# Early products by tile at later pivots, transposes of x between pivots, split weights in pieces, and attention work moved between engines

## What was changed

The products of the condition go from iterations 4, 5, 7 and 8 to 9, 10, 12 and 13, and the loops are turned: first the main part of all four column tiles, then the rest of all four. The exponential starts at iteration 20 with four parts an iteration. The nine groups of transposes of x go between pivots, every third from 36 on, through one PSUM bank. GpSimd takes the rests of the weights in the same pieces as ScalarE's rounding, between its additions. In the first attention GpSimd weights 12 of the 16 keys and VectorE 4; the exponentials lie beside the products, so that TensorE sums them as well; ScalarE does the modulation; statistics are stored for two samples at a time. In the second attention a copy of VectorE goes ahead. In the first two MLPs the transposes follow the second product, and the variance is done for four samples at once.

```diff
-                FIRST = 14
+                FIRST = 20
                 UNITS = 2 * (4 + DOUBLINGS)
                 sc_of = (sc_a, sc_b)
                 pair_of = (pair45, pair67)
@@ -212,15 +212,17 @@
 
                 parts, todo = [[] for _ in range(R + LAG + 1)], [(u, q) for u in range(UNITS) for q in range(HALF)]
                 for i in range(FIRST, R + LAG):
-                    for _ in range(4 if i % 2 else 3):
+                    for _ in range(4):
...
+                turn_at = {36 + 3 * g: g for g in range(9)}
...
+                for l, pieces in enumerate((1, 2, 4)):
+                    wide = SPLIT_W[l] // pieces
+                    copied += [(l, which, slice(n * wide, (n + 1) * wide)) for which in range(2) for n in range(pieces)]
+                copy_at = dict(enumerate(copied, 40))
...
+                        def low_part(n):
+                            l, which, cols = copied[n]
+                            high = (w_hi, w_st)[which][l][:, cols]
+                            pool.wait_ge(hi_done, n + 1)
+                            nc.gpsimd.tensor_tensor((w_lo, w_st)[which][l][:, cols], w_raw[l][:, which, cols], high, ALU.subtract).then_inc(lo_done, 1)
...
+                            if k == 1:
+                                pool.wait_ge(x_in, 16)
+                                nc.gpsimd.tensor_copy(x_tail[:, :, :], x_all[:, :, P:D]).then_inc(xtail_done, 1)
...
+                                if k:
+                                    low_part(2 * (k - 1) + h)
+                        for n in range(2 * (DOUBLINGS - 2), len(copied)):
+                            low_part(n)
...
+                        def untangle(g):
+                            act.wait_ge(xt_mm, g + 1)
+                            src = bank[1][:, :].rearrange("p (s c) -> p s c", c=T)
+                            nc.scalar.copy(xt_main[:, 4 * g:4 * g + 4, :] if g < 8 else xt_tail[:, :, :], src).then_inc(xt_ev, 1)
...
+                            if i in turn_at:
+                                untangle(turn_at[i])
...
-                            if i in (4, 5):
-                                if i == 4:
+                            if i in (9, 10):
+                                x = i - 9
+                                if i == 9:
                                     pe.wait_ge(sc_done, 2)
                                     pe.wait_ge(skew_in, 32)
-                                for n in range(4):
-                                    cols = slice((4 * (i - 4) + n) * 512, (4 * (i - 4) + n + 1) * 512)
-                                    dst = pair45[n * B:(n + 1) * B, (i - 4) * 512:(i - 3) * 512]
-                                    nc.tensor.matmul(dst, sc0[:, :], sk0[:, cols], start=True, stop=False)
-                                    mm = nc.tensor.matmul(dst, sc1[:, :], sk1[:, cols], start=False, stop=True)
+                                for k, (sc, sk) in enumerate(((sc0, sk0), (sc1, sk1))):
+                                    for n in range(4):
+                                        cols = slice((4 * x + n) * 512, (4 * x + n + 1) * 512)
+                                        mm = nc.tensor.matmul(pair45[n * B:(n + 1) * B, x * 512:(x + 1) * 512], sc[:, :], sk[:, cols], start=k == 0, stop=k == 1)
                                 mm.then_inc(raw_mm, 1)
-                            if i in (7, 8):
-                                if i == 7:
+                            if i in (12, 13):
+                                x = i - 12
+                                if i == 12:
                                     pe.wait_ge(ada_in, 32)
-                                for n in range((4, 2)[i - 7]):
-                                    l, half = (4 * (i - 7) + n) // 2, n % 2
-                                    dst = bank[i - 1][n * B:(n + 1) * B, 0:3 * D]
-                                    cols = slice(half * 3 * D, (half + 1) * 3 * D)
-                                    nc.tensor.matmul(dst, sc0[:, :], ada0[:, l, cols], start=True, stop=False)
-                                    mm = nc.tensor.matmul(dst, sc1[:, :], ada1[:, l, cols], start=False, stop=True)
+                                for k, (sc, wa) in enumerate(((sc0, ada0), (sc1, ada1))):
+                                    for n in range((4, 2)[x]):
+                                        l, half = (4 * x + n) // 2, n % 2
+                                        mm = nc.tensor.matmul(bank[6 + x][n * B:(n + 1) * B, 0:3 * D], sc[:, :], wa[:, l, half * 3 * D:(half + 1) * 3 * D], start=k == 0, stop=k == 1)
                                 mm.then_inc(ada_mm, 1)
...
-                            if i == 11:
+                            if i == 15:
...
+                        def turned(g):
+
+                            if g == 0:
+                                pe.wait_ge(x_in, 16)
+                            if g:
+                                pe.wait_ge(xt_ev, g)
+                            if g == 8:
+                                pe.wait_ge(xtail_done, 1)
+                            for s in range(4):
+                                src = x_all[:, 4 * g + s, 0:P] if g < 8 else x_tail[:, 8 * s:8 * s + 8, :].rearrange("p b f -> p (b f)")
+                                mm = nc.tensor.transpose(bank[1][:, s * T:(s + 1) * T], src, ident[:, :])
+                            mm.then_inc(xt_mm, 1)
...
-                                    nc.tensor.matmul(bank[k % 2][0:R, 0:R + 1], pick, am[:, k:k + R + 1], start=True, stop=True).then_inc(a_row, 1)
+                                    nc.tensor.matmul(bank[0][0:R, 0:R + 1], pick, am[:, k:k + R + 1], start=True, stop=True).then_inc(a_row, 1)
...
+                                turned(turn_at[i])
 
                         pe.wait_ge(tail_ev, 1)
+                        pe.wait_ge(xt_ev, 9)
...
-                        turned(0)
-                        turned(1)
...
-            prob = tsb("h_prob", [P, 2, H, H])
-            rsum = tsb("h_rsum", [P, 2, H])
-            pv_prod = tsb("h_pv_prod", [P, 2, H, H, DH])
+            rsum = tsb("h_rsum", [P, H])
+            pv_prod = tsb("h_pv_prod", [P, 2, H, H, DH + 1])
+            POOL_KEYS = H - 4
...
+            def weigh(eng, u, k):
+                n = k.stop - k.start
+                return eng.tensor_tensor(pv_prod[:, u, k, :, 0:DH], pv_prod[:, u, k, :, DH].unsqueeze(3).to_broadcast([P, n, H, DH]),
+                                         vv[:, u, k.start * DH:k.stop * DH].rearrange("p (k d) -> p k d", d=DH).unsqueeze(2).to_broadcast([P, n, H, DH]), ALU.mult)
...
+                                if k == POOL_KEYS:
+                                    pe.wait_ge(S["pv_rest"], b)
+                                mm = nc.tensor.matmul(b_sum[w][:, 0:H * (DH + 1)], ident[:, :], pv_prod[:, w, k, :, :].rearrange("p h d -> p (h d)"), start=(k == 0), stop=(k == H - 1))
...
+                            nc.scalar.activation(pv_prod[:, u, :, :, DH].rearrange("p k h -> p h k"), score[:, u, :, :], ACT.Exp, scale=SM).then_inc(S["exp_done"], 1)
...
+                            nc.scalar.activation(ht0[:, u, :], b_tp[:, 0:T], ACT.Identity, bias=mod[:, 0, 0, bass.ds(b + 2, 1)], scale=mod[:, 0, 1, bass.ds(b + 2, 1)]).then_inc(S["ht_done"], 1)
+                            nc.scalar.activation(ht1[0:DT, u, :], b_tp[0:DT, T:2 * T], ACT.Identity, bias=modt[0:DT, 0, 0, bass.ds(b + 2, 1)], scale=modt[0:DT, 0, 1, bass.ds(b + 2, 1)]).then_inc(S["ht_done"], 1)
...
+                            weigh(nc.gpsimd, u, slice(0, POOL_KEYS)).then_inc(S["pv_done"], 1)
...
+                            weigh(nc.vector, w, slice(POOL_KEYS, H)).then_inc(S["pv_rest"], 1)
...
-                            nc.vector.tensor_scalar(ht0[:, u, :], b_tp[:, 0:T], mod[:, 0, 1, bass.ds(b + 2, 1)], mod[:, 0, 0, bass.ds(b + 2, 1)], ALU.mult, ALU.add).then_inc(S["ht_done"], 1)
-                            nc.vector.tensor_scalar(ht1[0:DT, u, :], b_tp[0:DT, T:2 * T], modt[0:DT, 0, 1, bass.ds(b + 2, 1)], modt[0:DT, 0, 0, bass.ds(b + 2, 1)], ALU.mult, ALU.add).then_inc(S["ht_done"], 1)
...
-                            nc.vector.tensor_reduce(rsum[:, u, :], prob[:, u, :, :], AX.X, ALU.add).then_inc(S["sum_done"], 1)
...
+                            sums = b_sum[w][:, 0:H * (DH + 1)].rearrange("p (h d) -> p h d", d=DH + 1)
+                            dve.wait_ge(S["pvsum_mm"], b)
+                            nc.vector.reciprocal(rsum[:, :], sums[:, :, DH]).then_inc(S["rsum_done"], 1)
...
+                            if has(b, 1):
+                                dve.wait_ge(S["qs_mm"], n + 2)
+                                nc.vector.tensor_copy(qs[:, (v + 1) % 4, :, :], tp16).then_inc(S["qs_done"], 1)
                             if rms and has(b, R):
...
-                            if has(b, 1):
-                                dve.wait_ge(S["qs_mm"], n + 2)
-                                nc.vector.tensor_copy(qs[:, (v + 1) % 4, :, :], tp16).then_inc(S["qs_done"], 1)
...
```

(94 more changed lines are left out.)

12 lines of the change are left out of this document (removed).

## The computation

```python
# block 0: a rotation by a matrix exponential, in the column space of P
U, _ = jnp.linalg.qr(P)                          # P is 144 x 64
v = jax.nn.silu(cond) @ W.T + b
A = A.at[:, iu, ju].set(v).at[:, ju, iu].set(-v) # 64 x 64 for each sample
z = jnp.einsum('btn,nd->btd', x, U)
z_rot = jnp.einsum('btd,bde->bte', z, expm(A))
x = x + jnp.einsum('btd,nd->btn', z_rot - z, U)
# blocks 1 to 3: ada = condition products, 6 x 144 values a sample; 16 heads of 9
x = x + gate_msa * attention(modulate(norm(x), shift_msa, scale_msa))
x = x + gate_mlp * mlp(modulate(norm(x), shift_mlp, scale_mlp))
# block 1 and 3 LayerNorm, block 2 RMSNorm (also on q and k);
# block 3's MLP has 4 experts, the top 2 weighted by a softmax
```

## Baseline

| what | value |
|---|---|
| median of 3 executions | 1724.35 us (1721.11 to 1727.78) |
| the profiled execution, its own time and its span | 1725.25 us, 1723.5 us |
| mean granted clock of TensorE, share of full | 0.913 |
| front end up to the last pivot, 0 to 183 us | PE busy 146.8, DVE 106.0, ACT 62.0, POOL 37.3 us |
| from there to the next stage, 183 to 208 us | PE 13.0, DVE 11.5, ACT 8.0, POOL 20.4 us |
| first instruction of the rotation (L671) | starts at 208.65 us |
| rotation, 208 to 237 us | PE 22.8, DVE 18.9 us |
| first attention, 237 to 460 us of it | DVE busy 206.7 of 223, PE 174.6, POOL 119.5, ACT 34.7 us |
| first MLP, 550 to 635 us | PE 70.3 of 85, DVE 60.8 us |
| second attention, 655 to 945 us | DVE 235.7 of 290, PE 221.6, ACT 216.3, POOL 197.7 us |
| second MLP, 970 to 1055 us | PE 65.9 of 85, DVE 56.1 us |
| the `ada` product, two instructions of 432 columns (L454 or L455) | 1.65 us |
| sixteen instructions of four groups of transposes of x (L515) | 3.40 us |
| VectorE's product of q and k in the first attention (L895), 2304 elements a partition | 2.55 us |

### Its profile

How to read it: one execution, slowest core, us unless ns; L and a number is a source line. 1 busy time by engine, 2 the same in 40 slices (tenths; PEclk the granted TensorE clock), 3 DMA queues, 4 the chain that set the end, 5 groups by cost and what they waited for, 6 DMA issues and landing times. The chain is left out here.

```text
span 1723.5 us, 38066 instructions
## 1 busy us (share of the span) xinstructions
PE 1416.8 (82%) x13241; PEld 1114.6 (65%) x13241; DVE 1132.0 (66%) x3366; ACT 746.9 (43%) x1703; POOL 624.4 (36%) x953
## 2 busy tenths in 40 slices
PE   6888668787884983788888589499999699999998
PEld 1266437676663772566666477367777588888887
DVE  2378489999995675788888655678887533333321
ACT  1136311111111322787888333289998333333332
POOL 0042525555553232777776132234444200000000
PEclk9989778999997996799999799699999899999999
DMA  2330111111112001000000100100000000000000
GB/s 94 110 132 2 52 62 16 16 17 15 17 17 67 1 0 55 2 2 0 0 0 2 56 1 0 56 2 1 0 0 2 1 8 8 8 5 2 8 8 14
DMA packets 85838, 37.08 MB, mean 22 GB/s; under 512 B 70028, under 2 KB 82896, under 8 KB 84437
## 3 DMA queue, kind: packets, MB, share of 16 engines
q1 hardware_dynamic: 85014, 33.22, 7.4%
q10 hardware_dynamic: 720, 2.50, 0.4%
HBM read 30.35 MB, written 5.35 MB: 21 GB/s over the span
## 5 line engine op out<-in xcount | busy, mean ns | idle before, releaser
L1510 ACT ACTIVATE m_hid<-bank 128x512 f32<-128x512 f32 (+1 forms) x240 | 141.0, 597 | 285.8 <-PE bank L1425 285.6
L1435 PE MATMUL bank<-w_main,m_hid 128*128 128x144 f32 x1536 | 232.1, 296 | 9.0 <-DVE m_upd L1580 6.3
L1435 PEld LDWEIGHTS bank<-w_main,m_hid 128*128 128x128 f32 x1536 | 211.6, 197 | 14.2 <-ACT m_hid L1510 4.6
L862 POOL TENSOR_TENSOR h_pv_prod<-h_prob,h_v 128x2304 f32<-128x2304 f32 x32 | 146.0, 4562 | 124.3 <-ACT h_prob L842 123.8
L1529 POOL TENSOR_TENSOR m_lo<-m_h,m_hi 128x512 fp32r<-128x512 f32 x24 | 31.1, 1297 | 403.6 <-ACT m_hi L1492 403.6
L1284 DVE TENSOR_REDUCE a_rmax<-bank 128x8 f32<-128x1024 f32 x128 | 156.3, 1221 | 28.9 <-PE bank L1058 26.5
L813 PE MATMUL bank<-h_pv_prod,ident 128*128 128x144 f32 x1024 | 147.4, 308 | 2.9 <-POOL h_pv_prod L862 2.9
L813 PEld LDWEIGHTS bank<-h_pv_prod,ident 128*128 128x128 f32 x1024 | 144.7, 211 | 4.5 <-POOL h_pv_prod L862 3.4
L1580 DVE SCALAR_TENSOR_TENSOR m_upd<-bank,m_wts,m_upd 128x144 f32<-128x144 f32 x96 | 30.8, 363 | 175.1 <-PE bank L1435 175.1
L1164 ACT ACTIVATE a_pt<-bank 128x512 f32<-128x512 f32 x256 | 136.1, 579 | 8.3 <-PE bank L1069 8.3
L1422 PE MATMUL bank<-m_hi,w_hi 128*128 128x512 f32 (+1 forms) x240 | 100.0, 417 | 0.0
(11 more groups left out here) (359 smaller groups left out, 3530.4 us busy)
## 6 DMA issues: line engine op xcount, KB each, us to landing
gate_all<-gates_dram SPq DMA_DIRECT2D x6, 2304.0 KB, 8.7
x_all<-in_x SPq DMA_DIRECT2D x1, 2304.0 KB, 9.9
turned<-h_out SPq DMA_DIRECT2D x32, 72.0 KB, 5.7
h_y<-turned SPq DMA_DIRECT2D x32, 72.0 KB, 1.8
out<-x_all SPq DMA_DIRECT2D x8, 288.0 KB, 2.4
gate_all<-in_skew SPq DMA_DIRECT2D x1, 2048.0 KB
gate_all<-in_split SPq DMA_DIRECT2D x1, 1368.0 KB
gate_all<-in_stack SPq DMA_DIRECT2D x1, 1368.0 KB
```

Of the source, the lines that this page charges most:

```text
L862: nc.gpsimd.tensor_tensor(pv_prod[:, u, :, :, :], prob[:, u, :, :].rearrange("p h k -> p k h").unsqueeze(3).to_broadcast([P, H, H, DH]), v ...
L1435: mm = nc.tensor.matmul(b_fc2[s // 2][:, (s % 2) * D:(s % 2 + 1) * D], hid[0:k, e % 2 if experts > 1 else u, m, s * T:(s + 1) * T], wt, st ...
L1510: nc.scalar.activation(hid[0:width(m), e % 2 if experts > 1 else u, m, :], bank_of(u, e, m)[0:width(m), :], gelu).then_inc(S["gelu_done"], 1)
```

## On the chip

Run time went down by 4.1%.

The changed kernel takes 1654.78 us (median of 4 executions, 1653.48 to 1656.25) against 1725.84 us for the kernel before, run beside it. The ratio is 0.9592, with a 95% interval of 0.957 to 0.9615. The profiled execution has a span of 1653.6 us and a mean granted clock of 0.926.

The account below looks back on a forecast made before the run. The kernel was taken as a chain of stages, each with its own limit, four of them changed. The terms sum to 1724 - 76 = 1648 us, plus 4 us for the clock: 1652 us, range 1625 to 1686.

Parts of the forecast that it names:

- The rival: Front end: the products' later place is the main cause; order taken back stays within 5 us of 1655 us; no chance given.
- the tiles run together, and at a quarter of the time: Front end: neighbouring tiles overlap in the new order, so the condition's products take 12 us instead of 48, -36 us.
- Front end: Stage up to 208 us: products, weight wait, work between pivots and GpSimd's last subtraction together give -40 us.
- The products and the wait for the weights: Front end: -36 us from overlapping tiles and -8 us because pivots run while the weights land.
- The transposes and the denser parts: Front end: four more iterations without parts and nine transpose groups (0.85 us each) between pivots give back 10 us.
- the end of the front end behind the correcting product: End of the front end: GpSimd's last subtraction holds up the next stage; done earlier, -6 us.
- First attention: 237 to about 525 us: VectorE sets the period; 0.5 us less a step over 32 steps, -16 us.
- The small statistics: First attention: VectorE loses some small statistics, worth 0.2 us a step.
- Second attention: TensorE waits 28.2 us for the copy of `a_qs`; VectorE is nearly full, so half is taken, -14 us.
- First two MLPs: TensorE's 5.9 us wait in four groups for normalised rows partly becomes a wait for the last GELU; -6 us in 16 groups.
- The 4 us left for a lower granted clock: Whole kernel: 4 us added to the sum of 1648 us for a lower granted clock of TensorE.
- way to slower: Tiles don't overlap (products stay at 48 us) and VectorE's weighting costs 1.5 us: 1735 us; slower overall given 0.03.

## Afterwards

### Why the prediction was right, and which of its terms were not

The main cause of the gain is the order of the early products of the condition. Each is a main part and a rest that add up in a column tile 32 wide. Done tile by tile (main part, rest, next tile), 16 instructions took 14.7 us. With the main part of all four tiles first and then the rest of all four, they took 3.7 us, and all products together 13.8 instead of 48.4 us. TensorE works in order, so the pivots behind them start that much earlier. With this order taken back alone the kernel took 1689.6 us instead of 1654.8; put alone into the kernel before it took 1693.9 instead of 1724.1. The rival, that the later place does it, falls: with the place alone taken back the kernel took 1658.5 us.

This was forecast from the second layer's attention, where 32 instructions of the same width walk over four tiles in 1.08 us. The measured factor is 14.7 / 3.72 = 3.96 for four tiles, as the prediction took it. The Trainium skill ("TensorE: Matmul & The Clock Gate", Part 3: Packing small matmuls) says the same of the form: outputs placed at different groups of 32 PSUM partitions let matrix products run at once, 2.38 times faster with three tiles and 512 columns. This trace agrees that they run at once; with 3.96 for four tiles its factor is nearer to the number of tiles.

That the tiles run together, and at a quarter of the time, was right. That the total came within 3 us of the forecast 1652 is in part luck, as other terms missed in both directions:

- *Front end, 40 us forecast, 48.1 measured.* The products and the wait for the weights were put at 44; TensorE is 40.7 us ahead when the exponential begins in the changed kernel, as the stall behind ScalarE's issues of weight loads grew from 2.8 to 6.0 us. That growth was not in the sum. The transposes and the denser parts were to cost 10 us. From there to the product that corrects U the changed kernel takes 94.2 us (61.32 to 155.49), the kernel before 93.6 (102.00 to 195.57): 0.6 us more. That is two things that nearly cancel. From row product to row product of the same pivots the changed kernel loses 4.5 us: its lead is 40.5 us at the pivot behind the stall and 35.9 us at the last one (144.09 against 180.03 us). The chain from there to the correcting product gives 4.1 us back. The starts of the pivots' row products (L513) and of the groups of transposes (L492) in the timeline of PE show what a group costs:

```profile
92.90 0.47 PE L513 MATMUL bank<-am,ident 64*64 64x65 f32 x2
95.44 1.11 PE L492 MATMUL bank<-ident,x_all 128*128 128x128 f32 x4
96.48 0.48 PE L513 MATMUL bank<-am,ident 64*64 64x65 f32 x2
98.89 0.42 PE L513 MATMUL bank<-am,ident 64*64 64x65 f32 x2
...
103.31 0.66 PE L492 MATMUL bank<-ident,x_all 128*128 128x128 f32 x4
103.90 0.32 PE L513 MATMUL bank<-am,ident 64*64 64x65 f32 x2
105.30 0.33 PE L513 MATMUL bank<-am,ident 64*64 64x65 f32 x2
107.11 0.33 PE L513 MATMUL bank<-am,ident 64*64 64x65 f32 x2
...
109.47 0.33 PE L513 MATMUL bank<-am,ident 64*64 64x65 f32 x2
```

  At the full granted clock, from about 103 us on, three iterations with one group take 109.47 - 103.90 = 5.57 us; three without took 3 x 1.81 = 5.43 before. The iteration after the group is short by 0.4 us and nearly makes up for it: there TensorE does not set the pace (VectorE's instructions follow one another almost without a gap), and its busy time (0.85 us a group) was the wrong price. From about 89 to 103 us the granted clock was 0.5 (1.2 of 2.4 GHz), and there it was the right one: TensorE was busy 10.0 of the 10 us from 92 to 102, the iteration with the first group takes 3.58 us and the next one without a group 2.41, which is 1.2 us for a group of 1.11. Most of the 4.5 us is lost in the four iterations from 92.90 to 103.90 us, which take 11.0 us where the same ones took 7.2; the kernel before had its own stretch at half clock (118 to 132 us) some pivots earlier, with no transposes in it. By the traces the last chain is shorter because three of VectorE's instructions in it no longer run beside GpSimd's (the copy `qn_rep` took 2.29 us and takes 0.21, `ct` 1.75 and 0.22, `rn_diag` 1.23 and 0.22) and because two groups of transposes (1.97 us) no longer stand in it. No run has the transposes or the denser parts alone.
- *Of that, the end of the front end behind the correcting product, 6 us forecast, 8.0 measured.* From that product to the rotation's first copy it was 16.6 us and is 8.5. The forecast put this down to GpSimd's last subtraction. By the traces that is the smaller part: the last issue of the gates' transfer came 8.1 us after the correcting product (203.64) and now comes 2.0 us after it (157.47), because the last transposes and ScalarE's copies of them no longer stand ahead of it. With the 3.0 us that follow the issue now, the next stage would have started at 206.7 instead of 208.65 us in the kernel before, had GpSimd been done: an estimate of 2 us for GpSimd and 6 for the transposes and copies. No run separates them.
- *First attention, 16 us forecast, 6.5 in the traces and 6.9 when the stage alone was put back.* This is the term most off. The timeline of VectorE in the changed kernel, most of one step:

```profile
290.89 0.25 DVE L933 RECIPROCAL h_rsum<-bank 128x16 f32<-128x16 f32 x1
291.24 0.31 DVE L937 TENSOR_TENSOR h_out<-bank,h_rsum 128x144 f32<-128x144 f32 x1
...
292.82 0.75 DVE L792 TENSOR_TENSOR h_pv_prod<-h_pv_prod,h_v 128x576 f32<-128x576 f32 x1
293.49 2.55 DVE L919 TENSOR_TENSOR h_qk_prod<-h_qk 128x2304 f32<-128x2304 f32 x1
...
296.29 2.55 DVE L926 TENSOR_REDUCE h_score<-h_qk_prod 128x256 f32<-128x2304 f32 x1
298.87 0.42 DVE L929 TENSOR_REDUCE h_top<-h_score 128x16 f32<-128x256 f32 x1
```

  From start to start the removed instructions were worth 0.96 us (modulations 0.64, sum 0.32), as assumed, and the weighting costs 0.67. The small statistics gave 0.3 us in the mean (0.2 forecast). But the reciprocal now stands right ahead of its user and takes 0.35 us to the next start where it took 0.16, the product `h_out` behind it 0.23 where it took 0.16, and the sum over q and k 2.58 to the next start where it took 2.46: 0.4 us that were not in the forecast. In every second step the period went from 8.60 to 8.32; in the others, where VectorE now stores the statistics of two samples, only from 9.19 to 9.05. That is 0.21 us a step and not 0.5. Nor was there more to have by leaving the weighting to GpSimd: with all keys there the kernel took 1657.5 us, and its timeline shows that a small instruction of VectorE in each step lasted until GpSimd's product of 4.6 us was over.
- *Second attention, 14 us forecast, 7.0 in the traces, 6.3 when the copy alone was put back behind the small operations.* TensorE's wait of 28.2 us for that copy went down to 2.8. It turned into others, which the waits of the changed kernel from 640 to 880 us name:

```profile
POOL a_newt L1262 <- ACT a_rq L1218: 26.0, 29, 1.3
ACT a_rq L1218 <- DVE a_lnq L1316: 18.8, 27, 2.4
...
PE bank L1098 <- POOL a_stack L1282: 11.4, 27, 1.6
```

  The small operations that the copy overtook now come later by its 0.6 us, and ScalarE and GpSimd wait for them (the first two waits were 6.2 and 5.5 us in 240 us of the kernel before). VectorE is busy 212 of 240 us. The prediction saw that VectorE was nearly full and halved the wait; a quarter would have been right.
- *First two MLPs, 3 us each forecast, 3.9 and 3.7 measured* (from the starts of the stages in the traces, the latter with all that follows it; no run has this part alone). The 4 us left for a lower granted clock were not needed: its mean rose from 0.913 to 0.926.

The misses, +8 us in the front end, -9.5 and -7 in the attentions, +1.6 in the MLPs and +4 for the clock, nearly cancel. The terms that were mis-sized are the work put between the pivots (10 us forecast, 4.5 measured), the end of the front end (6 forecast, 8.0 measured, and mostly by another wait than the one named), the first attention (each instruction priced by itself, without what one costs that must wait for the one just ahead of it) and the second (half of a wait counted, a quarter gained). The forecast's way to slower, 1735 us, does not add up as written: with the products at 48 us and 1.5 us instead of 0.7 for the weighting its own terms give 1652 + 36 + 26 = 1714 us. The weighting measured 0.67 us.

### What to carry to other kernels

Where narrow products that add up in PSUM fill one column tile each, loop over the tiles inside and over the parts of the sum outside; it cost nothing here and gave a factor of 3.96. Price a move by the distance from start to start around it in the trace, and by who is waited for; the busy time of what is moved is the price only where its engine is busy throughout, as TensorE here at half clock (1.2 us for a group of transposes, and 0.14 us at full clock). A wait that is taken from one engine shows first as a wait of the next, so the waits on one instruction, added up, can be far more than what their removal gains: here four times.

### What the runs showed of the hardware that was not expected

In the old order, the rest of one tile (17 rows) is followed by the main part of the next tile (128 rows). These two write different tiles, yet they didn't overlap: the 16 instructions took 14.7 us, 0.92 each. In the new order eight instructions of one height stand together, two for each tile, and take the time of one tile's two. The weight loads show the same, first in the kernel before and then in the changed one:

```profile
24.89 0.18 PEld L444 LDWEIGHTS bank<-gate_all,sc 128*32 128x32 f32 x2 [1.66 <-issue]
```

```profile
23.37 0.20 PEld L458 LDWEIGHTS bank<-gate_all,sc 128*32 128x32 f32 x8
25.23 0.20 PEld L458 LDWEIGHTS bank<-gate_all,sc 17*32 17x32 f32 x8 [1.67 <-issue]
```

In the new order the eight loads of one height are done within 0.20 us. At every change of height, in both orders, the next load comes only after 1.66 or 1.67 us of idle time, when the products in front are almost over; in the old order this is so although the next tile is another one. Whether the change of rows or the order of the adding pair prevents the overlap was not tried.

Small instructions of VectorE lasted until GpSimd's elementwise product ended: 1.24 us for one of 0.35 (ending at 295.57, GpSimd at 295.47), 1.16 for one of 0.17 (304.10 and 304.07). In the kernel before it is seen too:

```profile
190.57 2.32 POOL L313 TENSOR_TENSOR w_lo<-gate_all,w_hi 128x1008 fp32r<-128x1008 f32 x1
190.68 2.29 DVE L627 COPY qn_rep<-qn 64x128 f32<-64x128 f32 x1
...
192.85 2.32 POOL L314 TENSOR_TENSOR w_st<-gate_all,w_st 128x1008 fp32r<-128x1008 f32 x1
...
193.50 1.75 DVE L632 SCALAR_TENSOR_TENSOR ct<-cw,ident 64x64 f32<-64x64 f32 x1
```

The copy ends at 192.97 with GpSimd's 192.89, `ct` at 195.25 with 195.17, and both take about 0.2 us where GpSimd is idle. In the trace all these stretched instructions end within 0.1 us of GpSimd's. Not every small instruction is held up: in the kernel before, a copy and a tensor-scalar operation with one element a partition took their usual 0.15 us (at 345.10 and 345.23) inside a product of GpSimd that lasted from 340.86 to 345.41 us. The Trainium skill ("SBUF — State Buffer", Who interferes with whom) says that VectorE's copies and tensor-scalar operations in their two-port modes, and its operations with two inputs in SBUF, share a port pair with GpSimd, which one holds for a whole instruction while the other blocks. The four stretched cases agree; in which mode VectorE ran them no trace shows.

An issue of a weight load on ScalarE's queue took 0.3 to 0.7 us in the kernel before, at a mean busy share of the DMA engines of 0.69. In the changed kernel the first of the nine took 1.73 us and the last two 2.11 and 2.22 us, at a share of 1.03, and ScalarE's root behind them started 8.3 us after its previous instruction. With the tile order taken back alone the same issues came 34 us later, again at a share of 1.03, and again the first and the last two were long (1.71, 2.10 and 2.62 us). With the place taken back alone they came at a share of 0.58, and the longest took 0.85 us. That goes with busy DMA engines as the cause, but no run changed these alone.
